# One graph layer on one core: a reordered VectorE edge loop, expert rows added straight into the output, and one VectorE pass to finish an expert block

## The chip, the cores and the metric

The kernel runs on one core of one Trainium2 chip. The metric is the device time in microseconds, the median of the runs of one kernel.

## The reference

`x` has 6250 nodes of 256 features, and 100000 edges (`src`, `dst`) are sorted by `dst`.

```python
xn  = layernorm(x)
x1  = x + gnn(xn, edges) + linear_attention(xn)     # 8 heads of 32
out = x1 + moe(layernorm(x1))                       # 8 experts, the best 2 of each node
# gnn: per edge and head: alpha = a_src.h[src] + a_dst.h[dst] + sum(relu(ea @ We.T + be) * h[dst]); leaky 0.2;
#      softmax over the edges of one dst; out[dst] = sum(attn * h[src]) + bias
# moe: for each node and each of its 2 experts e: p_e * (relu(x W1[e].T + b1[e]) W2[e].T + b2[e])
```

## The kernel before, in words

Everything is float32 unless said. Nodes lie in 49 tiles of 128 rows. The stages follow each other, each a block with a barrier at its end: `edge_tables` and `node_rows` (tables, projections), `linear_attention`, `edge_pass`, `gate`, `experts`. The order of instructions on each engine is written out by hand; semaphores tie the engines together.

**`linear_attention`** ends with 49 writes of `base_rows` from SyncE's queue (L1218). Ahead of these, the queue writes 128 KB of zeros to the last rows of `node_out` (L1214).

**`edge_pass`** takes the edges in 55 batches of 16 visits of 128 edges. It is a software pipeline over batches: in step n of VectorE (`batch`, L1080 to L1113) batch n is "new", n-1 is "met", n-2 is "old". A step has four quarters q. In each quarter VectorE runs, for the old batch, `weigh` (L1030, source rows times attention), then `accumulate` (L1041, adds a PSUM sum to its node tile); for the new batch two `multiply` (L1017) and one `reduce` (L1022). `one_hot` (L1008) runs twice in a step, the second at the end of quarter 3. In quarter 0 come `add_sources` (L1054), `fade_first` (L1048, rescales the first tile of the batch) and `leak` (L1058); in quarter 1 `scans` (L1064, L1066); in quarter 2 `across_visits` (L1070 to L1079). TensorE, in the same quarter, encodes and fetches two pairs of the new batch (L900, L913), then in quarter 0 `meet_fades` (L960), in 1 `turn_logits` (L941), in 2 `meet_ends` (L946); then `join` (L934, which adds a node tile from SBUF, waits for the accumulate of the quarter before) and `collect` (L928, waits for the `weigh` of this quarter); in quarter 3 `turn_back` (L951, L953), on which the next `weigh` waits. ScalarE stores the joined tile (L830), on which `fade_first` waits. GpSimd issues 16 gathers of source rows per batch (L755), four behind each `weigh` of three batches earlier.

**`gate`** averages the sums into x1 (7 chunks), scores, picks two experts per node, and lays the chosen rows of each expert into blocks of 128 (a block belongs to one expert, lanes left over are empty). Constants come from GpSimd (`consts_ready`). GpSimd also writes all of x1 into `node_out` with seven transfers (L1590). VectorE computes each row's place, then `expert_col`, `from_row` (which row a lane reads) and `to_row` (which row it adds to; an empty lane gets one of 128 rows past the end). Between all of this TensorE and ScalarE turn the weights of the experts (64 groups, L1821 and L1755) that SyncE's queue loads (L1542, three buffers). TensorE is in order: `turn_weights` of groups 16 to 23 stand ahead of the two counting matmuls (L1842, L1843), and ScalarE's copies of them stand ahead of the exponent of the gap (L1770).

**`experts`** runs 105 blocks. Per block: GpSimd gathers 128 rows of x1 with their tags (L1914); VectorE normalizes them in place (L2044); TensorE transposes (L1946), multiplies up (L1958) and down (L1967); ScalarE and VectorE each take half of the weight copy and of the relu. ScalarE then copies the result, scaled by the row weight (`out_copy`, L2000), VectorE adds the bias (`add_bias`, L2071), and GpSimd adds the 128 rows into `node_out` by an indirect DMA (`add_rows`, L1922), each after the one before has landed. At the end three queues copy `node_out` into `out` (`copy_out`, L1896).

```python
for s in range(4):                                  # TensorE in experts
    i = it * 4 + (1 + s)
    before = expert_of(pe, i - 1)
    turn(pe, i + 1, (s + 2) % 4)
    up(pe, (1 + s) % 2, i)
    down(pe, s % 2, i - 1, before)
```

## Time and profile before

| | us |
|---|---|
| median of 3 runs (2485.48 to 2487.38) | 2485.59 |
| the profiled execution, its own time | 2493.2 |
| its span | 2491.5 |
| granted TensorE clock in it, mean | 0.958 |

The span is the time from the first to the last instruction of the profiled execution; all rows below are of that one. A row of a timeline gives start, duration, engine, line, operation, output <- input, and in brackets how long the engine stood idle before and what ended that. Two instructions of one engine may overlap by some hundredths.

### The profile page before, as it was taken

How to read it: one execution, taken by the hardware profiler on the slowest of the kernel's cores; microseconds unless marked ns; L12 is line 12 of the kernel's file. 1: busy time of each engine (PE TensorE's matmuls, PEld its weight loads, DVE VectorE, ACT ScalarE, POOL GpSimd, SP SyncE). 2: the span in 40 equal slices, each digit the busy share in tenths (PEclk: the TensorE clock that was granted, in tenths of full speed). 3: DMA queues.
4: the chain of work that ended last, by engine and by line, in shares of the span. 5: the costliest groups of instructions: out<-in, count | busy, mean ns of one | idle time of the engine just before them, and what ended most of it. 6: DMA issues, size and time to landing. Idle time of an engine off the chain costs nothing. (4 is left out here: it accounts for less than half of the span.)

```text
span 2491.5 us, 57348 instructions
## 1 busy us (share of the span) xinstructions
PE 2150.1 (86%) x12949; PEld 1710.4 (69%) x12950; DVE 1776.1 (71%) x3745; ACT 1310.3 (53%) x3517; POOL 1248.2 (50%) x1418
## 2 busy tenths in 40 slices
PE   0597768999899989998998997878999999999993
PEld 0465436666666666666666665478999999999993
DVE  5788968999899989998998997773444444444441
ACT  0365536777677767776776775543343343433331
POOL 4121037777777767776777671153333433334331
PEclk9798889999999999999999998889999999999997
DMA  8233067777777767776778772961222222222224
GB/s 236 74 141 100 3 221 226 227 226 228 213 225 225 221 199 219 227 221 198 217 227 243 215 221 65 318 203 33 38 36 37 36 36 38 35 37 36 36 38 116
DMA packets 231253, 367.22 MB, mean 147 GB/s; under 512 B 48189, under 2 KB 177595, under 8 KB 230639
## 3 DMA queue, kind: packets, MB, share of 16 engines
q0 software_dynamic: 64912, 161.90, 26.5%
q1 hardware_dynamic: 158323, 193.65, 24.9%
q10 hardware_dynamic: 7788, 9.19, 1.3%
q8 instruction: 74, 1.21, 0.2%
q14 instruction: 156, 1.28, 0.2%
HBM read 311.05 MB, written 61.96 MB: 150 GB/s over the span
## 5 line engine op out<-in xcount | busy, mean ns | idle before, releaser
L755 POOL DMA_INDIRECT rows<-h_rows,row_idx x880 | 835.1, 949 | 313.1 <-issue 278.1
L928 PE MATMUL ps_sum<-weighted,onehot_f 128*128 128x264 f32 x1760 | 446.3, 397 | 0.3
L1958 PE MATMUL e_ps_ht<-e_rows_t,w_now 128*128 128x128 f32 x3360 | 394.9, 276 | 0.0
L913 PE MATMUL ps_hd<-hd,onehot 128*128 128x264 bf16 x2640 | 378.0, 280 | 13.0 <-DMA hd<-hd_part_rows 6.4
L1958 PEld LDWEIGHTS e_ps_ht<-e_rows_t,w_now 128*128 128x128 f32 x3360 | 386.1, 193 | 0.1
L928 PEld LDWEIGHTS ps_sum<-weighted,onehot_f 128*128 128x128 f32 x1760 | 319.7, 192 | 91.6 <-ACT arena L830 43.2
L1967 PE MATMUL e_ps_y<-arena,hidden_t 128*128 x1680 | 379.8, 379 | 0.0
L1922 POOL DMA_INDIRECT node_out<-e_out,node_row x105 | 168.8, 1607 | 392.2 <-DVE e_out L2071 375.5
L780 ACT ACTIVATE enc<-ps_enc 128x512 f32<-128x512 f32 x440 | 261.1, 593 | 182.6 <-PE ps_enc L900 179.4
L1967 PEld LDWEIGHTS e_ps_y<-arena,hidden_t 128*128 128x128 f32 x1680 | 311.3, 190 | 38.0
L1017 DVE TENSOR_TENSOR prod<-enc,ps_hd 128x528 f32<-128x528 f32 x440 | 289.4, 697 | 24.7 <-PE ps_hd L913 22.1
L913 PEld LDWEIGHTS ps_hd<-hd,onehot 128*128 128x128 bf16 x2640 | 258.2, 99 | 63.2 <-issue 9.7
L788 ACT ACTIVATE away<-iota_row,local_col 128x128 f32<-128x128 f32 x880 | 300.2, 392 | 0.2
L1030 DVE TENSOR_TENSOR weighted<-rows,ps_misc 128x1056 f32<-128x1056 f32 x220 | 274.2, 1247 | 30.9 <-issue 15.3
L1022 DVE TENSOR_REDUCE alpha<-prod 128x32 f32<-128x1056 f32 x220 | 273.3, 1242 | 2.0
L2000 ACT ACTIVATE e_out<-e_ps_y,row_weight 128x256 f32<-128x256 f32 x105 | 49.7, 473 | 366.0 <-PE e_ps_y L1967 366.0
L2071 DVE SCALAR_TENSOR_TENSOR e_out<-b_rows,row_weight,e_out 128x256 f32<-128x256 f32 x105 | 50.9, 484 | 262.6 <-ACT e_out L2000 262.6
L934 PE MATMUL ps_sum<-arena,ident 128*128 x440 | 157.5, 440 | 75.5 <-DVE arena L1041 62.3
L900 PE MATMUL ps_enc<-enc_w,ea_t 128*128 128x256 bf16 x880 | 173.3, 279 | 33.0 <-issue 17.3
L830 ACT COPY arena<-ps_sum 128x264 f32 x220 | 83.2, 378 | 193.6 <-PE ps_sum L934 193.6
L2066 DVE COPY w_now<-w_t 128x1024 f32 x106 | 77.4, 731 | 129.2 <-PE e_ps_ht L1958 124.1
L2061 DVE TENSOR_SCALAR hidden_t<-e_ps_ht,b_cols 128x128 f32<-128x128 f32 x420 | 118.3, 344 | 61.6 <-PE e_ps_ht L1958 59.9
(368 smaller groups left out, 2877.9 us busy)
## 6 DMA issues: line engine op xcount, KB each, us to landing
hd<-hd_part_rows SPq DMA_DIRECT2D x440, 198.0 KB
loc_row<-local_rows SPq DMA_DIRECT2D x110, 256.0 KB
w_raw<-in_W SPq DMA_DIRECT2D x16, 1024.0 KB
rows<-h_rows,row_idx POOLq DMA_INDIRECT x880
hd_part_rows<-h_parts SPq DMA_DIRECT2D x49, 198.0 KB, 2.0
h_rows<-h_row SPq DMA_DIRECT2D x49, 136.0 KB, 1.7
base_rows<-base_ring SPq DMA_DIRECT2D x49, 128.0 KB, 1.7
g_base<-base_rows SPq DMA_DIRECT2D x7, 896.0 KB
```

Of the source, the lines that this page charges most:

```text
L755: pool.indirect_dma_start(rows[s][:, v, :], None, k.h_rows[:, :], bass.IndirectOffsetOnAxis(ap=src_idx[s][:, v:v + 1], axis=0)).then_inc(r ...
L780: nc.scalar.activation(enc[:, p % 2].rearrange("p v (h d) -> p v h d", d=HW)[:, :, :, 0:D], ps_enc[:, :, :].rearrange("p v (h d) -> p v h ...
L788: nc.scalar.activation(away[:, v, :], k.iota_row[:, :], ACT.Abs, scale=-1.0, bias=k.local_col[:, bass.ds(n * VB + (4 * q + v), 1)]).then_i ...
L900: last = nc.tensor.matmul(ps_enc[:, v, :], ea_t[half][:, c:c + P], k.enc_w[:, :], start=True, stop=True)
L913: last = nc.tensor.matmul(ps_hd[:, 2 * (p % 2) + v, 0:ROW], onehot[half][:, c:c + P], hd[p % 4][:, i * ROW:(i + 1) * ROW], start=i == 0, s ...
L928: last = nc.tensor.matmul(ps_sum[p % 2][:, 0:ROW], onehot_f[:, b, :], weighted[:, b, :], start=v == 0, stop=v == 1 and p % 2 == 0)
L1017: nc.vector.tensor_tensor(prod[:, b:b + 2, :], enc[:, p % 2], ps_hd[:, 2 * (p % 2):2 * (p % 2) + 2, 0:ROW], ALU.mult).then_inc(prod_done, 1)
L1022: nc.vector.tensor_reduce(alpha[:, s, 4 * q:4 * q + 4, :].rearrange("p v h -> p (v h)"), heads(prod[:, b:b + 4, :].rearrange("p v c -> p ( ...
L1030: nc.vector.tensor_tensor(weighted[:, b:b + 4, :].rearrange("p v (h d) -> p v h d", d=HW), rows[s][:, 4 * q:4 * q + 4, 0:ROW].rearrange("p ...
L1922: pool.indirect_dma_start(k.node_out[:, :], bass.IndirectOffsetOnAxis(ap=node_row[s][:, 0:1], axis=0), out[s][:, :], None, compute_op=ALU. ...
L1958: last = nc.tensor.matmul(ps_ht[n][:, m * P:(m + 1) * P], w1[s][:, 2 * a + n, m * P:(m + 1) * P], rows_t[s][:, a * P:(a + 1) * P], start=a ...
L1967: last = nc.tensor.matmul(ps_y[s][:, 0:C], hidden_t[s][:, m, :], k.w2_t[:, bass.ds(e * 4 + m // 2, 1), (m % 2) * C:(m % 2 + 1) * C], start ...
```

## The change

It reorders VectorE's step in the edge pass, drops `node_out`, and lets the output itself be the target of the adds. The output is zeroed in `linear_attention` by SyncE's queue. As it no longer holds x1, a row adds its own x1 once, in the block of its first expert. An empty lane adds zeros to a real row: that of the same lane in the block before, or, where there is none, to a spare node; these are worked out in the gate. The output has no padding rows, so the 22 padded nodes are masked. In the experts ScalarE's copy is gone, VectorE gets two operations that prepare a part of the result ahead (`own_rows`), and one that finishes it from PSUM (`finish`).

```diff
@@ edge_pass, VectorE, batch @@
                for q in range(4):
...
-                    if old:
-                        weigh(n - 2, q, s2)
                     if q == 0 and older:
                         accumulate(n - 3, 6, before[2])
                     if q > 0 and old:
                         accumulate(n - 2, 2 * (q - 1), (first if q == 2 else tiles)[(2 * (q - 1)) % 4])
+                    if old:
+                        weigh(n - 2, q, s2)
...
-                    if q == 0 and old:
-                        fade_first(n - 2, tiles[0])
-                        first = tiles
                     if met and q == 0:
                         leak(n - 1, s1)
...
+                    if new and q == 3 and not (isinstance(n, int) and n == NBATCH - 1):
+                        one_hot(n + 1, 0)
                     if new:
                         reduce(n, q, s)
-                    if new and q == 3 and not (isinstance(n, int) and n == NBATCH - 1):
-                        one_hot(n + 1, 0)
+                    if q == 0 and old:
+                        fade_first(n - 2, tiles[0])
+                        first = tiles
@@ linear_attention, SyncE @@
-            sp.dma_start(k.node_out[NPAD + 1:NPAD + P + 1, :], zeros[:, 0:C]).then_inc(cleared, 16)
+            sp.dma_start(k.out[0:(NT - 1) * P, :].rearrange("(t p) c -> p t c", p=P),
+                         zeros[:, 0:C].unsqueeze(1).to_broadcast([P, NT - 1, C])).then_inc(cleared, 16)
+            sp.dma_start(k.out[(NT - 1) * P:N, :], zeros[0:NLAST, 0:C]).then_inc(cleared, 16)
...
@@ gate, GpSimd @@
-            nc.gpsimd.tensor_copy(tags[:, :, 0], tile_start_i[:, :]).then_inc(consts_ready, 1)
-            link(nc.gpsimd.iota(no_node_i[:, :], [[1, 1]], NPAD + 1, 1))
-            nc.gpsimd.tensor_copy(no_node[:, :], no_node_i[:, :]).then_inc(consts_ready, 1)
-            pool.wait_ge(x1_ready, CHUNKS)
-            for c in range(CHUNKS):
-                pool.dma_start(k.node_out[...], k.acc[:, c * G:(c + 1) * G, 0:C]).then_inc(filled[c], 16)
+            link(nc.gpsimd.tensor_copy(tags[:, :, 0], tile_start_i[:, :]))
+            link(nc.gpsimd.tensor_scalar(is_node[:, :], k.iota_col[:, :], float(NLAST), None, ALU.is_lt))
+            nc.gpsimd.tensor_scalar(tags[:, NT - 1, 0:1], tags[:, NT - 1, 0:1], is_node[:, 0:1], None, ALU.mult).then_inc(consts_ready, 1)
@@ gate, VectorE @@
+            for hot in (first, second):
+                link(nc.vector.tensor_scalar(hot[:, NT - 1, :], ..., is_node[:, 0:1], None, ALU.mult))
...
+            link(nc.vector.tensor_scalar(few[:, :], by_expert[:, :, NT - 1], float(P), None, ALU.is_lt))
...
             link(nc.vector.tensor_copy(k.expert_row[:, :], k.expert_col[0:1, :]))
+            # 5 chained operations: a node of neither small expert (cand, marks, marks, spare), and beyond
+            nc.vector.tensor_scalar(spare_b[:, :], ones[:, :], spare[:, 0:1], None, ALU.mult).then_inc(spare_found, 1)
             dve.wait_ge(list_used, 2 * CHUNKS)
             link(nc.vector.tensor_copy(listed[:, :], ps_list[:, 0:NB]))
             link(nc.vector.tensor_copy(k.from_row[:, :], listed[:, :]))
-            (2 operations: vacant, to_row)
+            (3 operations on onward), dve.wait_ge(spare_spread, 1), (7 operations, the last writes to_row)
@@ gate, TensorE, after the lists, ahead of the last weight groups @@
+            pe.wait_ge(spare_found, 1)
+            nc.tensor.matmul(ps_before[:, 0:P], spare_b[:, :], k.ident[:, :], start=True, stop=True).then_inc(spare_spread, 1)
@@ experts @@
-        copy_out on SyncE, ScalarE and GpSimd
-        out_copy on ScalarE, add_bias on VectorE
...
-                pool.wait_ge(biased, i + 1)
+                pool.wait_ge(y_copied, i + 3)
...
-                pool.indirect_dma_start(k.node_out[:, :], ...
+                pool.indirect_dma_start(k.out[:, :], ...
...
+            def own_rows(i, s, e):
+                dve.wait_ge(tag_step, 2 * i + 2)
+                nc.vector.tensor_scalar(own_part[s % 2][:, :], k.b2_rows[:, bass.ds(e * C, C)], row_weight[s][:, 0:1], None, ALU.mult).then_inc(own_step, 1)
+                dve.wait_ge(own_step, i + 1)
+                nc.vector.scalar_tensor_tensor(own_part[s % 2][:, :], rows[s][:, 0:C], chosen[s][:, 0:1], own_part[s % 2][:, :],
+                                               ALU.mult, ALU.add).then_inc(tags_read, 1)
...
+            def finish(i, s, n):
+                dve.wait_ge(y_done, i + 1)
+                dve.wait_ge(tags_read, i + 1)
+                if n is not None:
+                    dve.wait_ge(out_sent[s], n * 16)
+                nc.vector.scalar_tensor_tensor(out[s][:, :], ps_y[s % 2][:, 0:C], row_weight[s][:, 0:1], own_part[s % 2][:, :],
+                                               ALU.mult, ALU.add).then_inc(y_copied, 1)
...
                     read_tags(i, (1 + s) % 4, None if first and s < 3 else turn - 1)
+                    own_rows(i, (1 + s) % 4, e)
                     relu_second((1 + s) % 2, i, e)
...
-                    add_bias(i - 1, s, expert_of(dve, i - 1))
+                    finish(i - 1, s, None if first else it)
```

Normalized rows go to a tile of their own (`rows_n`), as `own_rows` needs the raw ones.

## Rows read from the trace of the kernel before

**Rows 1.** Stretches: edge, gate, experts: from:to length, busy us PE PEld DVE ACT POOL, clock, DMA, GB/s
```profile
343.00:1544.40 1201.40, 1063.99 (x6160) 773.96 (x6161) 1080.48 (x1764) 816.75 (x2265) 837.84 (x884) 0.98 0.74 213
1544.40:1681.40 137.00, 106.31 (x662) 75.80 (x662) 106.46 (x234) 59.23 (x108) 47.30 (x71) 0.85 0.78 259
1681.40:2456.00 774.60, 764.92 (x5252) 715.47 (x5252) 320.19 (x1052) 299.19 (x737) 296.51 (x316) 0.99 0.22 36
```
**Rows 2.** Waits in the edge stage, VectorE's and, of the whole, TensorE's: us, times, longest
```profile
DVE arena L1048 <- ACT arena L830: 35.6, 53, 2.3
DVE weighted L1030 <- PE ps_misc L953: 14.2, 35, 3.2
...
PE ps_sum L934 <- DVE arena L1041: 62.3, 101, 1.1
```
**Rows 3.** Timeline of VectorE in one batch: four landmarks
```profile
801.38 0.29 DVE L1079 TENSOR_TENSOR shifted_sb<-ps_misc,best 128x128 f32<-128x128 f32 x1
...
807.53 1.25 DVE L1030 TENSOR_TENSOR weighted<-rows,ps_misc 128x1056 f32<-128x1056 f32 x1 [0.29 <-PE ps_misc L953]
...
811.14 0.49 DVE L1048 SCALAR_TENSOR_TENSOR arena<-ps_misc,not_first,arena 128x264 f32 x1 [0.59 <-ACT arena L830]
...
822.02 0.29 DVE L1079 TENSOR_TENSOR shifted_sb<-ps_misc,best 128x128 f32<-128x128 f32 x1
```
**Rows 4.** Timeline of TensorE in the same batch: the fades and one join
```profile
809.30 0.28 PE L960 MATMUL ps_misc<-fade_by_h,row_sel 128*128 128x8 f32 x2
...
825.34 0.71 PE L934 MATMUL ps_sum<-arena,ident 128*128 x2 [0.92 <-DVE arena L1041]
```
**Rows 5.** Timeline of GpSimd in the same batch: one gather of a group
```profile
812.29 0.95 POOL L755 DMA_INDIRECT rows<-h_rows,row_idx  x1 [0.30 <-issue]
```
**Rows 6.** Timeline of SyncE's queue in linear attention
```profile
233.49 0.35 SPq L1214 DMA_DIRECT2D node_out<-zero_rows  x1
310.19 19.68 SPq L1218 DMA_DIRECT2D base_rows<-base_ring  x32
```
**Rows 7.** Timeline of the gate, middle: GpSimd, TensorE, ScalarE, VectorE
```profile
1592.96 6.66 POOL L1590 DMA_DIRECT2D node_out<-arena  x7 [41.23 <-DVEq L1617]
...
1624.21 3.76 PE L1821 MATMUL w_ps<-ident,w_raw 128*128 128x128 f32 x16 [10.88 <-DMA w_raw<-in_W]
...
1628.61 1.28 ACT L1770 ACT_TABLE_LOAD   x1
...
1630.19 0.19 DVE L1668 TENSOR_SCALAR top<-gap 128x49 f32<-128x49 f32 x1 [7.84 <-ACT gap L1770]
```
**Rows 8.** Timeline of the gate, start: VectorE and GpSimd's last constant
```profile
1549.65 2.02 DVE L1615 TENSOR_TENSOR arena<-arena,g_base 128x1792 f32<-128x1792 f32 x1
1549.84 1.88 POOL L1586 CAST no_node<-no_node_i 128x1 f32<-128x1 int32 x1
```
**Rows 9.** Timeline of the gate, end: VectorE and ScalarE
```profile
1676.79 0.27 DVE L1716 COPY listed<-ps_list 128x106 f32<-128x106 f32 x1 [0.25 <-PE ps_list L1852]
...
1679.82 0.58 ACT L1755 COPY arena<-w_ps 128x512 f32<-128x512 f32 x1 [0.26 <-PE w_ps L1821]
```
**Rows 10.** Timeline of one expert block: VectorE and TensorE
```profile
2001.93 0.48 DVE L2071 SCALAR_TENSOR_TENSOR e_out<-b_rows,row_weight,e_out 128x256 f32<-128x256 f32 x1 [2.48 <-ACT e_out L2000]
...
2004.44 0.16 DVE L2056 TENSOR_TENSOR row_weight<-row_weight,e_rows 128x1 f32<-128x1 f32 x1
2005.25 1.13 DVE L2061 TENSOR_SCALAR hidden_t<-e_ps_ht,b_cols 128x128 f32<-128x128 f32 x4 [0.65 <-PE e_ps_ht L1958]
...
2008.36 0.38 PE L1946 MATMUL e_ps_x<-ident,e_rows 128*128 128x128 f32 x2
```
**Rows 11.** Timeline of the end: the last two adds and the copies out
```profile
2452.56 1.55 POOL L1922 DMA_INDIRECT node_out<-e_out,node_row  x1 [5.64 <-DVE e_out L2071]
...
2456.98 1.55 POOL L1922 DMA_INDIRECT node_out<-e_out,node_row  x1 [2.87 <-DMA node_out<-e_out,node_row]
2460.81 0.61 SPq L1896 DMA_DIRECT2D out<-node_out  x1
```

More of the change, by code:

```diff
@@ L1499, in gate @@
         listed = sb("listed", [P, NB])
-        vacant = sb("vacant", [P, NB])
+        over = cand[:, :, :].rearrange("p t e -> p (t e)")
+        onward, vacant, beyond = over[:, 0:NB], over[:, NB:2 * NB], over[:, 2 * NB:3 * NB]
+        spare_b = before
         ps_s = ps("g_ps_s", [P, NT * NE])
@@ L1891, in expert_of @@
             return eng.value_load(k.expert_row[0:1, bass.ds(i, 1)], min_val=0, max_val=NE - 1)
-        def copy_out(eng, part):
-            rows = slice(part * N // 30 * 10, (part + 1) * N // 30 * 10)
-            eng.wait_ge(out_sent[0], 16 * (fours + 1))
-            eng.dma_start(k.out[rows, :].rearrange("(p r) c -> p (r c)", r=10),
-                          k.node_out[1 + rows.start:1 + rows.stop, :].rearrange("(p r) c -> p (r c)", r=10)).then_inc(copied_out[part], 16)
-            eng.wait_ge(copied_out[part], 16)
-        @block.sync
-        def _(sp):
-            copy_out(sp, 0)
         @block.gpsimd
@@ L1938, in _ @@
             add_rows(blocks - 1, 0, fours)
-            copy_out(pool, 2)
+            for r in range(4):
+                pool.wait_ge(out_sent[r], 16 * (fours + (1 if r == 0 else 0)))
         def turn(pe, i, s):
@@ L1945, in turn @@
             for a in range(2):
-                last = nc.tensor.transpose(ps_x[s % 2][:, a * P:(a + 1) * P], rows[s][:, a * P:(a + 1) * P], k.ident[:, :])
+                last = nc.tensor.transpose(ps_x[s % 2][:, a * P:(a + 1) * P], rows_n[s][:, a * P:(a + 1) * P], k.ident[:, :])
             last.then_inc(turned, 1)
@@ L2099, in _ @@
             turn_of_four(fours - 1, False, 3)
-            add_bias(blocks - 1, 0, expert_of(dve, blocks - 1))
+            finish(blocks - 1, 0, fours)
 def program(nc, k):
```

78 lines of the change are left out of this document (38 added, 40 removed).

## The prediction

> **What bounds the kernel now.** I read the stretches by stage first [rows 1]. In the experts TensorE is busy 764.9 of 774.6 us, VectorE 320 and ScalarE 299: only TensorE counts there. In the edge stage, 1201.4 us long, VectorE is busy 1080 and TensorE 1064. With two engines that near to each other the waits decide, so I read the groups of waits next [rows 2] and then the timeline of one batch, engine by engine [rows 3 to 5]. One batch takes 20.64 us (from `shifted_sb` at 801.38 to 822.02 [rows 3]); there are 55. In it VectorE stands idle twice: 0.29 us ahead of `weigh` of quarter 0, until TensorE's transpose, and 0.59 us ahead of `fade_first`, until ScalarE's store. TensorE waits for VectorE in every quarter, most (0.92 us) for the accumulate of quarter 3 [rows 4]. In the whole trace it waits 62.3 us for accumulates [rows 2], 1.1 per batch. So VectorE, with 0.9 us of waits, is the tighter of the two, and TensorE waits mostly because VectorE hands it sums late. The gate is a chain through all engines [rows 7]. After the last add has landed, at 2460.81, a copy of the whole output runs alone until 2491.5 [rows 11].
>
> **The sum is made against the profiled execution, span 2491.5.** The median of the runs, 2485.6, is 5.9 us below this span; I subtract the same saving from it. About 0.2% (5 us) is what a measurement can tell from no change.
>
> **The copy at the end: -30.7 us.** From the issue at 2460.81 to 2491.5 nothing else runs [rows 11], and it is all removed. Nothing takes its place but GpSimd's wait for the last add, which already ended at 2460.81. The adds go on by the same kind of DMA, to `out` instead of `node_out`. In addition the last blocks are finished by one operation instead of two in a row (ScalarE's copy, then `add_bias`), so the add at 2452.56 can start some 0.6 us earlier and the last one, which waits for its landing, too: -0.6.
>
> **The zeroing, in linear attention: 0.** SyncE's queue has issued its small zero write by 233.49 and issues nothing more until 310.19 [rows 6]: a gap of 76 us. The new write is 6.4 MB. At the 36 GB/s of the experts stage it would not fit; but the gate stage moved 259 GB/s [rows 1], at which it takes 25 us, and even at 84 GB/s it would fit. The block ends only when it has landed, far later. Bounds: 0, and 10 us if it takes twice the gap's share I give it and delays the base writes behind it. I take 0.
>
> **The edge pass: -42 us.** Three moves, no instruction more or less.
> - `fade_first` goes from ahead of `leak` to behind `reduce`. What it waits for comes 0.59 us after VectorE first asks; behind `leak` and a `reduce` over as many elements as `weigh` has (1.25 us) it is long there. Over the whole stage this wait is 35.6 us in 53 times, the longest 2.3 [rows 2]. About 4 us of it belong to the two draining batches at the end, which have no `reduce` to stand in between: 31.5 go.
> - `accumulate` goes ahead of `weigh`. The wait for the transpose, 0.29 in this batch, was 14.2 us in 35 times with a longest of 3.2 [rows 2]; an accumulate (0.3 to 0.4 us) now fills it. Again about 4 us are of the drain: 10.1 go.
> - `one_hot` ahead of `reduce` in quarter 3: the reduce no longer waits for the product just written, some 0.1 us per batch. Against that `leak` and the accumulate behind `fade_first` now follow at once on what they read, 0.1 each. I put these together at 0.
>
> The two sums are 41.6, so -42. Does another engine stop VectorE from running through? Its batch would be 20.64 - 0.29 - 0.59, some 19.8 us. TensorE needs 20.64 less at least the 1.1 us that it waits for accumulates, at most 19.5: less than VectorE. An accumulate now comes a `weigh` (1.25 us [rows 3]) earlier, so the wait of 0.92 ahead of the join [rows 4] goes, and the joins stop being late. What is late next is `weigh` itself, which ends 0.3 later in its quarter: `meet_fades`, at 809.30 [rows 4], has to follow the `weigh` that ended at 807.53 + 1.25 = 808.78, 0.5 before. With TensorE further ahead it will wait for it by tenths, as will `turn_logits` and `meet_ends`; as long as TensorE's work and these waits stay below 19.8, VectorE does not notice. `fade_first` then has its fades and its store more than 1 us before it asks. Bounds for this part: 0 (each wait comes back at another place) and -50 (0.1 per batch from `one_hot`, and something from the drain). I take 42, since the rows name both waits and each has work put in front of it.
>
> **The gate: -3 us.** Gone are 6.4 MB that GpSimd issues from 1592.96 on [rows 7]. They share the DMA engines with the weights, for which TensorE waits 10.88 us until 1624.21. That delays the counting matmuls behind those groups, and ScalarE's exponent of the gap, on which VectorE stands idle 7.84 us, from 1622.35 to 1630.19. With the DMA engines free (7 transfers of 0.9 MB take 25 us of them at 259 GB/s [rows 1]) the weights come early enough, and VectorE waits only for the exponent itself. From ScalarE's table load at 1628.61 to VectorE's next operation it is 1.6 us, so VectorE goes on near 1624.1: -6; the counting matmuls, some 2 us, end by then or just after. Added on VectorE's chain are the two masks and `few`, 0.2 us each: +0.6. At the end, between `expert_row` (1676.5) and the lists at 1676.79 [rows 9], stand six more operations, by the 0.3 us of such a row some 2.2 us; TensorE's new matmul waits for them, and the last five weight groups, which end at 1680.4 with ScalarE's copy [rows 9], are queued behind it: +2.3. The eight further operations on VectorE, 2.4 us, run beside those groups. Sum -3.1. Bounds: -6 (the chain absorbs the additions) and +5 (the weights come no earlier).
>
> GpSimd's constants lose an iota and a cast and gain two operations. The last cast, of one column, took 1.88 us and ended together with VectorE's operation on two SBUF tiles that had begun just before it [rows 8]. The next operation of VectorE is a `bn_stats`, with one input. The two new ones cost between nothing and another 1.9 us. I take 0: VectorE needs what TensorE makes of the constants only behind seven `bn_stats`, each longer than the 0.27 us of a copy of 106 elements [rows 9], so some 2 us later. The Trainium skill, "SBUF — State Buffer", section "SBUF: two separate sides", says that GpSimd and a VectorE operation with two SBUF inputs take a shared port pair as a lock for the whole instruction. The trace agrees (1.88 us for one column), and by the rule the second new operation, beside `bn_stats`, would be free; priced at 1.9 us like the cast it would put up to 1 us on the gate.
>
> **The experts: 0.** A block takes 764.9 / 105 = 7.3 us [rows 1], of which VectorE works 3.0. It gets `own_rows`, two operations over 256 elements like L2071 (0.48 [rows 10]), and reads PSUM in `finish` instead of SBUF in `add_bias`: +0.9 us. They stand between the tags, done at 2004.60, and `relu_second`, at 2005.25 [rows 10]: 0.3 us of delay. Behind them are a relu (1.13) and a normalization of 256 elements (under 0.5), needed by TensorE's transpose at 2008.36: still 1 us early. `tags_read` comes 0.9 later, and with it the gather of the rows for three blocks later, which has two blocks' time to land. ScalarE loses 0.47.
>
> Sum: 30.7 + 0.6 + 42 + 3 = 76.3. 2485.6 - 76.3 = 2409.3, in the profiled execution a span near 2415.
>
> **The rivals.**
> - *GpSimd becomes the pace of the edge pass.* A gather and its gap take 0.95 + 0.30 = 1.25 us [rows 5], 16 of them 20.0, more than the 19.8 I give VectorE. For it: then a batch can't fall below 20.0, and only 0.64 x 50 = 32 us are won: 2419. Against it: rows gathered in one batch are read about a batch later, so GpSimd may fall behind by 0.2 us per batch, 11 us over 55, before anyone waits. 12%.
> - *The edge pass gives back its waits*: TensorE's wait for `weigh` moves into VectorE's through transpose and fades. Then only the rest stays: 2485.6 - 34 = 2452. For it: TensorE is busy nearly as long as VectorE. Against it: its 1.1 us of waits for accumulates. 10%. Halfway cases go to 2430.
> - *Slower: the adds into the output set the pace of the experts.* Each add waits for the one before; from one issue to the next it is 4.42 us in the tail [rows 11], against 7.3 us per block. Empty lanes now write to rows just written, and the target is another tensor. Should one add take over 7.3 us, each us more costs 105 us; from 8.0 us on (0.7 x 105 = 74) the kernel is slower than before. At 8.5 us it would take 2409 + 126 = 2535. Nothing in the rows points to it: 128 rows of 1 KB each time, before and after. 2%.
> - *The change doesn't free the weights*: the load is late for its own reasons. The gate then costs +3 instead of -3: 2415. 8%; it lies in the range.
>
> **How the numbers follow.** The forecast of 2409.3 has 68%, with its own range 2402 to 2416; the rivals 12, 10, 2 and 8%. The range goes from 2398 (edge 50, gate 6) to 2438, which takes in GpSimd's pace and half of the lost edge gain. Even with none of it the kernel is 34 us faster. Faster by over 5 us: 0.97; within: 0.01; slower: 0.02.
>
> **What would show it.** In the profile after: no transfer behind the last add; no wait of VectorE ahead of `fade_first` but in the drain, and batches 19.8 us apart; TensorE's wait for accumulate gone and small waits for `weigh` in its place; GpSimd without the waits for `weigh`, if it lags; in the gate 5 us less idle ahead of the gap's sum and about 2 us more of TensorE waiting for the spare node; expert blocks still 7.3 us long. A batch of 20.0 or 20.6 us, or longer blocks, would prove me wrong.

## The result, and the profile after

The changed kernel takes 2424.4 us (median of 4 runs, 2420.4 to 2429.7) against 2486.4 for the kernel before (4 runs): ratio 0.9752, 95% interval 0.9732 to 0.9772. The prediction was 2409.3 with a range of 2398 to 2438. So 62 us are saved instead of 76, and the time lies inside the range. The profiled execution of the changed kernel has a span of 2427.9, 63.6 us less than the 2491.5 of before.

First the stretches of the changed kernel, with the columns of [rows 1]: edge pass, gate, experts.

```profile
342.50:1506.30 1163.80, 1067.70 (x6160) 777.39 (x6161) 1082.73 (x1764) 814.80 (x2265) 839.43 (x884) 0.98 0.75 220
1506.30:1643.00 136.70, 109.08 (x664) 76.62 (x664) 111.38 (x251) 59.14 (x108) 41.09 (x64) 0.86 0.66 212
1643.00:2416.10 773.10, 763.93 (x5252) 714.48 (x5252) 406.83 (x1262) 259.43 (x632) 302.79 (x315) 0.99 0.22 36
```

VectorE has the same 1764 operations in the edge pass and the same busy time (1083 against 1080 us), in a stage that is 37.6 us shorter: what went is idle time, not work. In the experts VectorE has 87 us more to do and ScalarE 40 less, and the stage did not get longer by that.

Four marks can be read in every kernel's timeline: VectorE's first operation of the edge stage, its first of the gate (`rec`), ScalarE's first copy of expert weights (`w_now`), and the issue of the last add. They cut the profiled execution like this (us, worked out from these starts):

```
              edge     gate    experts   behind the last add's issue
before       1201.4   138.0    774.6     34.5
after        1163.8   136.9    772.9     11.8
difference    -37.6    -1.1     -1.7    -22.7      (and -0.5 ahead of the edge pass)
forecast      -42      -3       -0.6    -30.7
```

A single profile gives a stage's length only to some 5 us. Four kernels of this document have the old order of the edge pass, and their edge stage takes 1197.4 to 1202.3 us; three have the new order and a loop of 12 batches with `one_hot` held up as described below, and theirs takes 1159.4 to 1163.8, mostly because the few long batches at the loop's jumps differ. The length of the single batches repeats to hundredths, and the readings below rest on it.

**The end.** The timeline of the changed kernel's end: the last two blocks' `finish` on VectorE and the last two adds, which now go to `out`. The columns are start, busy us, engine, line, operation and tensors, and in brackets the idle time before and what ended it. Nothing is recorded behind the last line.

```profile
2410.44 0.48 DVE L2077 SCALAR_TENSOR_TENSOR e_out<-e_ps_y,row_weight,own_part 128x256 f32<-128x256 f32 x1 [2.19 <-PE e_ps_y L1976]
2411.75 1.55 POOL L1930 DMA_INDIRECT out<-e_out,node_row  x1 [5.64 <-DVE e_out L2077]
2413.89 0.48 DVE L2077 SCALAR_TENSOR_TENSOR e_out<-e_ps_y,row_weight,own_part 128x256 f32<-128x256 f32 x1 [2.97 <-PE e_ps_y L1976]
2416.14 1.55 POOL L1930 DMA_INDIRECT out<-e_out,node_row  x1 [2.84 <-DMA out<-e_out,node_row]
```

One operation stands between TensorE and the add, as forecast. The adds follow each other after 4.39 us, against 4.42 in [rows 11]. But 11.8 us lie between the last issue and the end of the span. The busy time of the engines in short stretches shows what happens there; the last two columns are the share of the DMA engines and GB/s. First the kernel after, then the kernel before behind the issue of its copy at 2460.81.

```profile
2418.00:2420.00 2.00, 0.00 (x0) 0.00 (x0) 0.00 (x0) 0.00 (x0) 0.00 (x0) 0.50 0.55 66
2420.00:2424.00 4.00, 0.00 (x0) 0.00 (x0) 0.00 (x0) 0.00 (x0) 0.00 (x0) 0.50 0.00 0
2424.00:2427.90 3.90, 0.00 (x0) 0.00 (x0) 0.00 (x0) 0.00 (x0) 0.00 (x0) 0.50 0.00 0
```

```profile
2461.00:2471.00 10.00, 0.00 (x0) 0.00 (x0) 0.00 (x0) 0.00 (x0) 0.60 (x1) 0.50 0.97 316
2471.00:2481.00 10.00, 0.00 (x0) 0.00 (x0) 0.00 (x0) 0.00 (x0) 0.00 (x0) 0.50 0.98 314
2481.00:2483.00 2.00, 0.00 (x0) 0.00 (x0) 0.00 (x0) 0.00 (x0) 0.00 (x0) 0.50 0.12 50
2483.00:2491.50 8.50, 0.00 (x0) 0.00 (x0) 0.00 (x0) 0.00 (x0) 0.00 (x0) 0.50 0.00 0
```

In both kernels the last 8 us or so hold no instruction and no byte (cut finer, the last bytes move 8.4 us before the end of the span after the change and some 9.5 us before it in the kernel before). The copy moved its data in about 21 us. The forecast took all 30.7 us behind its issue for the copy.

**The edge pass.** VectorE's and TensorE's waits there, after (us in total, times, longest):

```profile
DVE arena L1041 <- issue: 14.9, 4, 5.5
DVE alpha L1054 <- DMA rows<-h_rows,row_idx: 4.6, 2, 3.6
...
PE ps_misc L941 <- DVE weighted L1030: 16.7, 48, 3.5
PE ps_sum L928 <- DVE weighted L1030: 15.9, 51, 0.5
PE ps_misc L946 <- DVE weighted L1030: 13.1, 48, 1.1
```

Both waits of VectorE of [rows 2] are gone but for their share in the drain (the one ahead of `fade_first` is 3.7 us in 2 times, from 35.6 in 53). TensorE's 62.3 us of waits for accumulates are gone too, and waits for `weigh` stand in their place, as said. Yet most batches do not take 19.8 us. From one `scans` to the next the 54 intervals of the changed kernel are: 33 of 20.01 to 20.04, 13 of 19.76 to 19.93 (called free below), four of 26.0 to 28.1, where the loops of 12 batches jump back or end, and four others near the stage's two ends. Before, 47 were 20.6 to 20.9 and the four long ones 26.9 to 29.1. VectorE waits for nothing in the batches of 20.03. What is longer in them is one operation, the `one_hot` of quarter 3. VectorE's timeline of the changed kernel with that `one_hot` and the one in the next batch's quarter 1, and then GpSimd's of the same time:

```profile
812.57 0.71 DVE L1008 TENSOR_SCALAR onehot<-loc_row,iota_col 128x1024 bf16<-128x1024 bf16 x1
...
820.93 0.48 DVE L1008 TENSOR_SCALAR onehot<-loc_row,iota_col 128x1024 bf16<-128x1024 bf16 x1
```

```profile
812.08 0.95 POOL L755 DMA_INDIRECT rows<-h_rows,row_idx  x1 [0.30 <-issue]
813.33 0.95 POOL L755 DMA_INDIRECT rows<-h_rows,row_idx  x1 [0.30 <-issue]
```

The long one starts 0.49 us after a gather, the short ones at other points of a gather. It is so in every batch between 700 and 893 us, all of them 20.03 long. And 20.03 us are 16 gathers of 1.252 us, GpSimd's own beat. So VectorE seems to be tied to GpSimd, not by data but by this one operation: in each batch it would gain 0.26 us on GpSimd, and it loses nearly all of that there again (0.71 less 0.48 is 0.23). This was the question for the experiments.

### The profile page after: what moved, and what is told of

Same layout as the page of the kernel before. It is cut to its first block and busy times, and to the rows that moved or that the text cites. A ratio compares the mean times of both kernels' runs of the same rounds, so it can differ in the third digit from the quotient of the medians.

```text
span 2427.9 us, 57209 instructions
## 1 busy us (share of the span) xinstructions
PE 2155.9 (89%) x12951; PEld 1713.8 (71%) x12952; DVE 1869.9 (77%) x3972; ACT 1268.5 (52%) x3412; POOL 1248.9 (51%) x1410
## 5 line engine op out<-in xcount | busy, mean ns | idle before, releaser
L755 POOL DMA_INDIRECT rows<-h_rows,row_idx x880 | 836.7, 951 | 275.6 <-issue 263.4
L928 PEld LDWEIGHTS ps_sum<-weighted,onehot_f 128*128 128x128 f32 x1760 | 319.7, 192 | 117.8 <-issue 34.5
L1930 POOL DMA_INDIRECT out<-e_out,node_row x105 | 169.0, 1610 | 386.5 <-DVE e_out L2077 369.7
L2001 ACT COPY e_rows_t<-e_ps_x 128x256 f32<-128x256 f32 x106 | 39.4, 372 | 450.6 <-PE e_ps_x L1955 450.6
L2077 DVE SCALAR_TENSOR_TENSOR e_out<-e_ps_y,row_weight,own_part 128x256 f32<-128x256 f32 x105 | 50.8, 484 | 190.4 <-PE e_ps_y L1976 190.4
L1922 POOL DMA_INDIRECT e_rows<-x_rows,from_row_now x106 | 112.7, 1063 | 84.4 <-POOL from_row_now L1919 83.6
L900 PEld LDWEIGHTS ps_enc<-enc_w,ea_t 128*128 128x128 bf16 x880 | 70.6, 100 | 119.0 <-ACT enc L780 62.5
```

The source lines that it names most:

```text
L755: pool.indirect_dma_start(rows[s][:, v, :], None, k.h_rows[:, :], bass.IndirectOffsetOnAxis(ap=src_idx[s][:, v:v + 1], axis=0)).then_inc(r ...
L900: last = nc.tensor.matmul(ps_enc[:, v, :], ea_t[half][:, c:c + P], k.enc_w[:, :], start=True, stop=True)
L928: last = nc.tensor.matmul(ps_sum[p % 2][:, 0:ROW], onehot_f[:, b, :], weighted[:, b, :], start=v == 0, stop=v == 1 and p % 2 == 0)
L1930: pool.indirect_dma_start(k.out[:, :], bass.IndirectOffsetOnAxis(ap=node_row[s][:, 0:1], axis=0), out[s][:, :], None, compute_op=ALU.add). ...
```

## The experiments

### The two halves of the change, each alone

The new order of the edge pass on the kernel before:

```diff
-                    if old:
-                        weigh(n - 2, q, s2)
                     if q == 0 and older:
                         accumulate(n - 3, 6, before[2])
                     if q > 0 and old:
                         accumulate(n - 2, 2 * (q - 1), ...)
+                    if old:
+                        weigh(n - 2, q, s2)
...
-                    if q == 0 and old:
-                        fade_first(n - 2, tiles[0])
-                        first = tiles
...
+                    if new and q == 3 and not (...): one_hot(n + 1, 0)
                     if new:
                         reduce(n, q, s)
-                    if new and q == 3 and not (...): one_hot(n + 1, 0)
+                    if q == 0 and old:
+                        fade_first(n - 2, tiles[0])
+                        first = tiles
```

> The kernel before with nothing but the new order of VectorE's steps in the edge pass. Theory, that the parts simply add: the edge stage of the changed kernel's profile is 37.6 us shorter than before (its start at 343.05 and 342.54, the gate's first operation at 1544.41 and 1506.31), so this kernel takes 2486.4 - 37.6 = 2449, with batches of 20.03 and 19.77. Rival, that the edge pass needs the rest of the change (the old zero writes or the spare memory) to reach this: 2455 or more.

Measured: 2447.9 us (4 runs) against 2487.8, ratio 0.9836 [0.9815, 0.9856], 39.9 us saved. The stage takes 1159.9 us. 32 batches take 20.0 and 12 take 19.8 to 19.9, like the changed kernel. The edge gain needs nothing of the rest.

The changed kernel with this hunk taken back:

> The changed kernel with the old order of VectorE's steps in the edge pass. Theory: end of the kernel -22.5 (of the 30.7 us behind the last add some 8 stay, in which nothing is recorded), gate -1.1, experts' start and finish -1.6, together -25: 2461. Rival, the sum of the prediction (the whole 30.7 goes, gate -3): 2452. Batches of 20.6 to 20.8 in either case.

Measured: 2464.0 against 2487.8, ratio 0.9900 [0.9884, 0.9917], 23.8 saved, near the theory's 25 and clear of the prediction's 34. Edge stage 1201.5 as before. The two halves add up to 63.7 us, the change has 62: no interaction shows.

### The two moves of the edge pass, one at a time

On the kernel before, `fade_first` behind `reduce` and nothing else:

```diff
-                    if q == 0 and old:
-                        fade_first(n - 2, tiles[0])
-                        first = tiles
                     if met and q == 0:
                         leak(n - 1, s1)
...
                     if new and q == 3 and not (...): one_hot(n + 1, 0)
+                    if q == 0 and old:
+                        fade_first(n - 2, tiles[0])
+                        first = tiles
```

> The kernel before with one move alone: fade_first behind reduce. Prediction's term: its wait of 31.5 us goes, the stage is 30 us shorter, batches 20.05 to 20.15. Rival, that the store it waits for, or the fades, come later by as much: 10 us or less. With GpSimd's beat (20.03, or 20.16 with the old place of the one_hot) as a floor nothing below 20.16 is to be had.

Measured (one run, read by the marks): stage 1167.7, 33.7 us shorter; 2458.8 in all. VectorE's waits in the edge stage of this kernel show the wait down to the drain's:

```profile
DVE arena L1048 <- ACT arena L830: 3.5, 2, 2.0
DVE weighted L1030 <- PE ps_misc L953: 8.2, 16, 3.2
```

The term of 31.5 us was right. But most batches are 20.05 already, and between 795 and 856 us every `one_hot` of that place is 0.66 to 0.67 long with a gather under way for 0.53 to 0.54 us: this one move comes within hundredths of GpSimd's beat. It does not show that the beat stopped it there, as 20.64 less the wait of 0.59 is 20.05 too.

`accumulate` ahead of `weigh` and nothing else (the first hunk above):

> The kernel before with one move alone: accumulate ahead of weigh. Prediction's term: the wait for the transpose, 10.1 us, goes: stage 10 us shorter, batches 20.35. Rival: fade_first, right behind, waits for the same store as before and takes it all back, since that store follows from TensorE's join: 0 to 3 us, its wait growing from 35.6 to some 45 us.

Measured (one run): stage 1181.5, 19.9 us shorter, twice the term of 10.1; batches of 20.31 with some of 20.6; 2474.0 in all. The rival is refuted, too: the wait ahead of `fade_first` stays what it was (35.6 before). From VectorE's waits in this kernel:

```profile
DVE arena L1048 <- ACT arena L830: 36.6, 52, 2.4
```

Some 7 us of it come in the four long batches (106.1 us together against 113.1; kernels of one order differ here by 4), the rest is about 0.3 per batch, the wait for the transpose as it stands in [rows 3]. Together the two moves alone would save 53.6 us; both (with the `one_hot`) save 37.6 to 41.5, more of a gap than the spread of two stages explains. Something seems to stop VectorE at 20.03.

### Is it GpSimd's beat?

The changed kernel with `reduce` put back ahead of `one_hot` in quarter 3:

```diff
-                    if new and q == 3 and not (...): one_hot(n + 1, 0)
                     if new:
                         reduce(n, q, s)
+                    if new and q == 3 and not (...): one_hot(n + 1, 0)
```

> The changed kernel with one step of the edge pass put back: reduce ahead of one_hot in quarter 3. In the changed kernel 33 of 46 undisturbed batches take 20.02 to 20.05 us, which is 16 gathers of 1.25, and in them the one_hot of quarter 3 takes 0.70 to 0.72 instead of 0.48, with a gather under way since 0.50 us; VectorE waits for no rows. Theory: VectorE is tied to GpSimd's beat by that operation, wherever it stands; the batches stay at 20.03 and the time within 3 us of the changed kernel's 2424. Rival 1, VectorE's own work sets the pace and the reduce now waits for its product: +0.1 per batch, +5 us. Rival 2, the place of the one_hot alone makes it long: 0.23 x 33 = 8 us faster than the changed kernel.

Measured: ratio to before 0.9752 [0.9734, 0.9769], the same as the changed kernel's; 2428.4 us. In the profile the stage is 1168.9, 5.1 us more than in the changed kernel's. Most batches are 20.15 to 20.17, the free ones 19.96: VectorE's own batch is 0.2 longer than the 19.77 with the new order, yet the tied ones only 0.13. The `one_hot` is long again, in its new place (0.66 to 0.67, a gather 0.53 to 0.54 under way). And GpSimd's beat has grown: two gathers of the batch, which start while VectorE is at its operations ahead of a `reduce`, are longer. GpSimd's timeline of this kernel:

```profile
804.15 0.98 POOL L755 DMA_INDIRECT rows<-h_rows,row_idx  x1 [0.30 <-issue]
...
809.19 1.04 POOL L755 DMA_INDIRECT rows<-h_rows,row_idx  x1 [0.30 <-issue]
```

16 x 1.252 + 0.03 + 0.09 = 20.15, the batch that was measured. So the place is not the cause (rival 2 falls), and the batch follows GpSimd's beat where that changes. My figure for this run, an unchanged 20.03, was wrong.

A memset of one column on GpSimd in every batch:

```diff
+                pool.wait_ge(idle_set, n + 1)
+                pool.sem_inc(pool_seen, 1)
+                nc.gpsimd.memset(idle[:, :], 0.0).then_inc(idle_set, 1)
                 for v in range(VB):
```

> The changed kernel with one small GpSimd operation more per batch (a memset of one column, ahead of the first gather). Theory of the tie: GpSimd's beat becomes longer than the 0.26 us by which the long one_hot can hold VectorE back (19.77 + 0.26 = 20.03), so the two come apart: most batches 19.77 to 19.9, one_hot 0.48 in most of them, and the time 3 to 8 us shorter than the changed kernel's, though work was added. Rival, GpSimd's pace is the bound through the rows themselves: each batch longer by what was added (0.1 to 0.3 us), VectorE waiting for rows, 5 to 15 us slower.

Measured: 2422.8, ratio 0.9739 [0.9723, 0.9755], not told apart from the changed kernel. 38 batches take 20.02 to 20.05. Both expectations fail, because the beat was not touched: the memset went into the 0.30 us between two gathers, and the next one starts 1.25 after the last as ever. GpSimd's timeline of this kernel:

```profile
804.11 0.95 POOL L760 DMA_INDIRECT rows<-h_rows,row_idx  x1 [0.30 <-issue]
805.06 0.11 POOL L755 MEMSET idle<- 128x1 f32 x1
805.36 0.95 POOL L760 DMA_INDIRECT rows<-h_rows,row_idx  x1 [0.19 <-issue]
```

So the same with 256 columns:

```diff
-        idle = sb("idle", [P, 1])
+        idle = sb("idle", [P, 256])
```

> The changed kernel with a longer GpSimd operation per batch, a memset of 256 columns, 0.31 us (the small one of a_pool_op took 0.11 and fitted into the 0.30 between two gathers, so that the beat stayed at 1.25). Now one gap per batch becomes 0.5, GpSimd's beat 20.23. Theory of the tie: the long one_hot would have to hold VectorE back by 0.46 per batch, and the most it was seen to take is 0.24; the two come apart, VectorE's batches are 19.77 to 19.95, GpSimd falls behind by up to 0.46 a batch (5 us over 12 batches, caught up at the loop's restart): 3 to 8 us less than the changed kernel. Rival, rows in time are what counts: batches of 20.23, VectorE waiting for rows, +9 us.

Measured: 2427.6 against 2492.9, ratio 0.9734 [0.9715, 0.9752]; stage 1161.3. The memset takes 0.33 and the gathers around it start 1.43 apart. **The tie breaks**: 33 batches of 19.76 to 19.81, against 13 free ones in the changed kernel, and the mean `one_hot` of the stage goes from 563 ns to 488. The costliest groups by line, the number before the last bar's idle time being the mean; first the changed kernel, then this one:

```profile
L1008 DVE TENSOR_SCALAR onehot<-loc_row,iota_col 128x1024 bf16<-128x1024 bf16 x110 | 61.9, 563 | 8.5 <-DMA loc_row<-local_rows 8.5
```

```profile
L1014 DVE TENSOR_SCALAR onehot<-loc_row,iota_col 128x1024 bf16<-128x1024 bf16 x110 | 53.7, 488 | 8.0 <-DMA loc_row<-local_rows 8.0
```

But all except one are behind the first jump of the loop. Up to there VectorE takes 20.1 to 21.7 per batch and waits for rows, as the rival says. Its waits of this kernel between 343 and 640 us:

```profile
DVE alpha L1060 <- DMA rows<-h_rows,row_idx: 12.6, 13, 4.7
```

Each theory is right for a part: GpSimd has no lead in the first turn and must be waited for; the stretch at each jump gives it one, which then lasts for twelve batches. The 3 to 8 us that were expected from it do not show, though: the ratio is not told apart from the changed kernel's 0.9752 [0.9732, 0.9772], and 1161.3 lies among the stages of the tied kernels. What is won behind the first jump is lost ahead of it.

Last, VectorE's side, one more operation per batch:

```diff
+                nc.vector.tensor_reduce(across_2[:, :], other[:, :, :], AX.X, ALU.max)
                 dve.wait_ge(best_step, m * 6 + 6)
                 nc.vector.tensor_tensor(shifted[:, :], ps_alpha[:, :], best[:, :], ALU.subtract)
```

> The changed kernel with one more VectorE operation per batch, a second reduce of 128x68 (0.22 us), of no use. Theory, GpSimd's beat sets the batch: those of 20.03 stay (19.77 + 0.22 = 19.99, and the one_hot is longer by what is left), the 13 of 19.77 to 19.9 become 19.99 to 20.03, the stage is 2 to 3 us longer. Rival, VectorE's work sets the batch: each one 0.22 longer, 20.25, the stage 12 us longer.

Measured (one run): 2419.5 against 2492.9, stage 1156.8. Neither came true. The operation costs nothing: from the start of the pair of `best` to that of `shifted_sb` it is 0.79 us with it and 0.78 without, as it seems to run while the next one waits for `best` anyway, and free batches are 19.78. But it moves VectorE by hundredths against GpSimd, and that decides. Two batches of this run, `one_hot` and gather each (VectorE's timeline, then GpSimd's):

```profile
792.21 0.70 DVE L1009 TENSOR_SCALAR onehot<-loc_row,iota_col 128x1024 bf16<-128x1024 bf16 x1
...
812.26 0.48 DVE L1009 TENSOR_SCALAR onehot<-loc_row,iota_col 128x1024 bf16<-128x1024 bf16 x1
```

```profile
791.71 0.95 POOL L756 DMA_INDIRECT rows<-h_rows,row_idx  x1 [0.30 <-issue]
...
811.78 1.08 POOL L756 DMA_INDIRECT rows<-h_rows,row_idx  x1 [0.30 <-issue]
```

At 0.50 us after the gather's start `one_hot` waits (0.70) and the gather is undisturbed (0.95). At 0.48 it is the other way round: `one_hot` 0.48, gather 1.08. Whoever comes first holds the other off. All `one_hot`s of this run fit one pattern. Those that start 0.50 to 0.64 us behind a gather's start end about 1.20 behind it, however late they came (0.50 + 0.70, 0.56 + 0.64, 0.60 + 0.60). Those that start 0.38 to 0.48 behind it take 0.48, and the gather ends 0.12 after them (0.98, 1.00, 1.06 and 1.08 long for starts at 0.38, 0.40, 0.46 and 0.48). So `one_hot` is held up only in a stretch from about 0.49 to 0.72 us of the gather, and the gather only if it reaches its last 0.12 us while `one_hot` still runs. A second such place is a gather's start: where `one_hot` starts 0.15 us ahead of it, the gather takes 1.15. A `one_hot` that starts 0.03 to 0.35 us behind a gather's start, or 0.82 to 0.86, is 0.48 or 0.49 long and the gather 0.95 or 0.96.

Here the tie does not last: 22 intervals are 19.77 to 19.90, and the others near 20 come one at a time between them.

### The end and the gate

The kernel before without its copy:

```diff
-            eng.dma_start(k.out[rows, :].rearrange(...), k.node_out[...].rearrange(...)).then_inc(copied_out[part], 16)
-            eng.wait_ge(copied_out[part], 16)
```

> The kernel before without its final copy from node_out to the output (the output stays unwritten; the waits for the last add stay). Prediction's term: everything behind the last add's landing goes, the span ends where the copy was issued, 30.7 us earlier. Theory from the two profiles: the copy moved data for 20 us only (from 2462 to 2482), and some 8 us in which nothing is recorded stand at the end of either kernel; the span gets 22 to 23 us shorter.

Measured: 2470.9 (2 runs) against 2489.8, ratio 0.9924 [0.9904, 0.9944], 18.9 us saved with an interval of 14 to 24. Span 2468.6, and 12.0 us behind the last add's issue where the kernel before has 34.5: by these marks the copy is worth 22.5 us. 7.6 us of nothing stay. Busy times of this kernel's last stretch:

```profile
2461.00:2468.60 7.60, 0.00 (x0) 0.00 (x0) 0.00 (x0) 0.00 (x0) 0.00 (x0) 0.50 0.00 0
```

The kernel before with the fill of `node_out` moved to linear attention, as zeros:

```diff
-            pool.wait_ge(x1_ready, CHUNKS)
-            for c in range(CHUNKS):
-                pool.dma_start(k.node_out[...], k.acc[:, c * G:(c + 1) * G, 0:C]).then_inc(filled[c], 16)
...
-                            act.wait_ge(filled[c], 16)
...
+            sp.dma_start(k.node_out[1:NPAD + 1, :].rearrange("(t p) c -> p t c", p=P),
+                         zeros[:, 0:C].unsqueeze(1).to_broadcast([P, NT, C])).then_inc(cleared, 16)
```

> The kernel before, its node_out filled with zeros during the linear attention instead of with the rows from SBUF during the gate, and ScalarE's waits for that fill gone (the output so lacks x1 itself). Prediction's term: VectorE's wait of 7.84 us for the exponent shrinks to under 1, the gate is 6 us shorter. Rival, seen in the changed kernel, that TensorE then runs its counting matmuls at the lower clock after an idle stretch and VectorE waits for them instead: 4 to 5 us shorter, a wait of 1.5 us ahead of the scan. Second rival, that the weights are late by themselves: no change. The zeroing of 6.4 MB in linear attention costs nothing by either.

Measured (one run): 2483.1. VectorE's timeline of this kernel, the first user of the exponent and the scan:

```profile
1618.99 0.19 DVE L1665 TENSOR_SCALAR top<-gap 128x49 f32<-128x49 f32 x1 [0.31 <-ACT gap L1763]
...
1621.71 0.97 DVE L1672 TENSOR_TENSOR_SCAN arena<-anew,g_ps_x 128x392 f32<-128x392 f32 x1 [1.47 <-PE g_ps_x L1836]
```

The changed kernel has the same two numbers, 0.31 and 1.47. The first rival holds. To judge the gate by time it has to be cut, since its first part differs from run to run of the same code. The columns are us from `rec` to `rstd`'s reciprocal, on to the sum of the gap, on to the copy of the lists, and on to the first `w_now`:

```
                  to rstd   to gap   to lists   to w_now
before             66.7      11.0     54.6       5.6
e_edge_only        64.3      11.0     53.0       5.6     (gate as before)
e_fade_last        66.0      11.0     54.2       5.6     (gate as before)
e_no_fill          65.8      11.0     48.7       5.6
after              68.5      11.5     51.3       5.6
e_rest_only        66.7      11.6     51.2       5.6     (gate as after)
a_long48           64.3      11.5     51.2       6.3     (gate as after)
```

Removing the fill is worth 5.4 us (54.1, the mean of five profiles with this code, less 48.7 in one profile), the change's own additions cost 0.5 ahead of the gap (the masks) and 2.5 behind it (51.2 less 48.7), which leaves 2.4. The first column covers 64.3 to 66.7 before and 64.3 to 68.5 after; in the changed kernel's profile it happened to be long. Where it was long, TensorE's granted clock was at the lower of its two levels (0.50) in the second ten microseconds of the gate; where it was short, in the kernel with the edge part alone, it was 0.89 there. That is how a net of 2.4 can show as 1.1. The last column is 5.6 or 6.3 in kernels with the same gate: in `a_long48`, and also in `a_onehot_back` and `a_pool_long`, TensorE's last eight matmuls of the weights take 1.97 us, in the changed kernel and in `e_rest_only` 1.14 to 1.15. In all of these but the changed kernel TensorE had waited 2.0 to 2.1 us just before.

The additions can be seen in VectorE's timeline of the changed kernel, ahead of the lists:

```profile
1635.01 0.84 DVE L1719 TENSOR_TENSOR cand<-arena,few 128x392 f32<-128x392 f32 x1
...
1637.38 0.29 DVE L1724 TENSOR_SCALAR before<-ones_sq,spare_node 128x128 f32<-128x128 f32 x1
1637.58 0.26 DVE L1726 COPY listed<-ps_list 128x106 f32<-128x106 f32 x1
...
1640.77 0.27 DVE L1738 SCALAR_TENSOR_TENSOR to_row<-cand,listed 128x106 uint32<-128x106 f32 x1
```

The six new operations hold up the lists by 2.57 us. The eight behind are done at 1641.04, together with ScalarE's last weight copy (1641.09), so ScalarE's work covers them, though with nothing to spare.

### Versions that beat both

If VectorE cannot get away from GpSimd, the four long batches are what is left. More batches in the loop's body, and, in the same kernel, four more groups of weights ahead of the counting matmuls:

```diff
-LONG = 12
+LONG = 24
...
-            for g in range(EARLY, EARLY + 8):
+            for g in range(EARLY, EARLY + 12):
```

> The changed kernel with two edits, which act in different stages. (1) The loops of the edge pass hold 24 batches in their body instead of 12, so that two of the four restarts go; a batch with a restart takes 26.0 to 28.1 us against 20.0. Theory: -12 to -14 us. Rival, that GpSimd needs those pauses to catch up, or that the stretch is a fetch that comes with the length of the code and not with the jump: 0 to -6. (2) In the gate four more groups of weights are turned ahead of the counting matmuls, in the 7.4 us in which TensorE idles before them. Theory: TensorE's clock stays up, counting takes 2.3 instead of 3.2 us, VectorE's wait of 1.47 ahead of the scan halves, the gate is 0.7 to 1.5 us shorter. Rival: nothing, as the stage's end is set by GpSimd's and VectorE's lists.

Measured: 2417.4 against 2489.8, ratio 0.9709 [0.9693, 0.9725]; stage 1150.9, 12.9 less. The edge part came true, but now VectorE waits 12.1 us for rows. The gate part did not: after an idle stretch of 4.66 us instead of 7.38 the counting matmuls take 1.68 and 1.51 us as before (1.67 and 1.51), and VectorE's wait of 1.47 is unchanged; and the last column of the table above became 6.6. TensorE waited 2.14 us there and then took 1.97 us for the last eight matmuls instead of 1.15, but three kernels with the changed kernel's own gate do the same and have 6.3; so only some 0.3 us are left that this edit could have cost. It gains nothing and is dropped.

```diff
-LONG = 12
+LONG = 48
```

> The changed kernel with 48 batches in the body of the edge pass's loops (one turn) instead of 12, the gate untouched. With 24 the stage was 1150.9 us against 1163.8, with two long batches left (25.6 and 25.4) and VectorE waiting 12.1 us for rows. Theory, GpSimd's beat is now the floor: the long batch at the one remaining jump goes (-5.5), what GpSimd gained there is lost, so that most batches take 20.03 to 20.2; stage 1145 to 1150 us, in all 12 to 17 us faster than the changed kernel's 2424 and 0 to 5 faster than with 24. Rival, VectorE is free of GpSimd once there are no jumps: batches of 19.77, stage below 1140 us, 22 us or more faster than the changed kernel.

Measured: 2411.3 us (5 runs, 2407.2 to 2412.1) against 2491.7, ratio 0.9671 [0.9657, 0.9684], clear of the changed kernel's 0.9752 [0.9732, 0.9772]. Stage 1147.2, as the theory said; 38 batches take 20.03 to 20.05, only five 19.8, and of the long ones one of 25.7 is left. GpSimd now never stops. Its costliest group by line:

```profile
L755 POOL DMA_INDIRECT rows<-h_rows,row_idx x880 | 836.7, 951 | 268.1 <-issue 267.8 <-DVE weighted L1030 0.3
```

836.7 + 268.1 = 1104.8 us of the 1147 are its 880 gathers, 1.255 each, with 0.3 us of waiting for VectorE (12.2 in the changed kernel). What was a tie is now the floor of this stage: further gains need fewer or cheaper gathers. The gate of this profile also had a short first part; the stage times leave 16.6 us to the edge pass.

## Why the prediction was right or wrong

The total was 14 us short (62 against 76), in the range, and of the right sign. That the copy went and that the two waits of the edge pass could be filled is what the runs show too. That the edge pass came within 4.4 us of its term is in part luck, as a loss and some gains that the forecast did not have nearly cancel. Point by point:

- **The copy at the end, -30.7: wrong by 8 us.** The step that failed is "from the issue at 2460.81 to 2491.5 nothing else runs, and it is all removed". Nothing else ran, but not all of it was the copy: leaving out the copy alone saves 22.5 us of the span, and 8 us without instruction or transfer end either kernel. The DMA columns of the last stretch would have told it. This is more than half of the miss (12.7 us in the profiled spans).
- **Finish, -0.6:** the add to add distance and the single operation are as forecast; the stretch from the first `w_now` to the last issue is 1.7 shorter.
- **Zeroing, 0:** held. The two writes are issued at 232.85 and 233.30, and the edge stage starts at 342.54 instead of 343.05.
- **Edge pass, -42: measured -37.6 and, alone, -41.5.** The waits go as forecast, the first move alone is worth 33.7 (forecast 31.5). The step that failed is that VectorE runs at 19.8 once they are gone: most batches are 20.03. That is the pace of the first rival, at 12%, but by another way than it had in mind. It thought of rows that come late; in the changed kernel VectorE waits 4.6 us for rows in all, and its `one_hot` is held off by the gathers. Against 19.77 that is 0.26 x 33 = 8.6 us, an estimate: where the tie does not last, in the run with one more VectorE operation, the stage is 1156.8, only 2.6 to 7.0 us less than in the tied kernels, and GpSimd's own 20.03 stays a floor over many batches. Against the 8.6 stand two gains that the forecast did not have: the second move worth twice its term when alone, and 5.3 us less in the four long batches, part of which may be spread.
- **`one_hot` ahead of `reduce`, 0:** it was worth 0.2 per free batch and 0.13 per tied one.
- **Gate, -3: measured -1.1,** of which the parts are right: the fill 5.4 (forecast 6), the additions 3.0 (forecast 2.9). VectorE's wait for the exponent went from 7.84 to 0.31, but 1.47 came in its place ahead of the scan, for the counting matmuls. The forecast gave these some 2 us; they start behind 7.38 us of idle TensorE, at a granted clock of 0.50, and take 1.67 and 1.51 where they took 1.47 and 0.82. The remaining 1.3 are mostly the spread of the gate's first part. Where the additions cost is seen on VectorE: its own six operations ahead of the lists make up the 2.5. TensorE's wait for the spare node is 0.60 in this profile and 2.0 to 2.1 in four others with the same gate, with the same 51.2 to 51.3 up to the lists.
- **GpSimd's constants, 0:** the last cast of before took 1.88; of the two new operations one took 1.93 and the second 0.30, beside a `bn_stats`. So the second new operation was free here, as in six of the seven other kernels with this gate; in `a_pool_op`, where it fell beside an operation on two SBUF tiles, it took 2.03.
- **Experts, 0:** blocks stay at 7.25 us with 87 us more for VectorE. The adds into the output never set the pace, the rival at 2% did not come, nor did the one in which the edge pass gives back its waits: TensorE's new waits for `weigh` are about 0.3 us each and do not reach VectorE.

The Trainium skill, "SBUF — State Buffer", section "SBUF: two separate sides", says that VectorE in a 2-port performance mode and GpSimd take their shared ports as a lock, that the first to start gets it and the other blocks fully, and that GpSimd cannot write the descriptors of its DMAs meanwhile. The run with the extra VectorE operation agrees in that either holds off the other, in both directions, 0.02 us apart. In one point the measurement differs: by the Trainium skill the lock is held for the whole instruction; here a `one_hot` that starts 0.1 us after a gather is not held up (0.48), and one at 0.50 takes 0.70, where waiting for the gather's end at 0.95 would have made it 0.93. What a gather keeps from `one_hot` is short stretches of it. Which mode `one_hot` runs in, and that ports are what the two share, no view shows.

## What to carry to other kernels

A wait removed from the engine that sets the pace is worth its time only down to the next engine's beat: work that beat out (16 gathers x 1.25 us) as a floor, and remember that an engine can be tied to another without a single wait for it in the profile; the only sign here was one operation (`one_hot`, 0.70) that is longer than its twins (0.48). Before crediting a removed transfer with the time up to the end of the span, look at the stretch by its DMA bytes. And cut a stage at fixed marks before reading a gain of one or two microseconds from it; here the same code differed by 4 us in a part that the change did not touch.

## What was not expected of the hardware

- Two engines fall into step though neither waits for the other's data: VectorE's batch, 19.77 by itself, stayed at 20.03 for up to ten batches in a row (for 28 in the version with one turn of the loop) with the same `one_hot` 0.48 to 0.51 us behind a gather's start each time. GpSimd work of 0.18 us per batch more untied them.
- 0.02 us in the order of two starts decide whether `one_hot` (0.48 or 0.70) or the gather (0.95 or 1.08) is the longer.
- The four long batches of the edge pass (26 to 29 us against 20) go with the loop: with 48 batches in the body one of them is left.
- Some 8 us without instruction or transfer stand at the end of the kernel before, the changed one and the one without the copy. What is done in them no view shows.
